# Vision tower on one core: where the weights of two quantised feed-forwards are prepared, how their maxima are taken, and how their tails are ordered

**Trace summary.** One profiled execution on the slowest core, in us unless ns is written; L12 is line 12 of the kernel. 1 busy time (PEld: TensorE's weight loads), 2 busy tenths in 40 slices (PEclk: granted clock), 3 DMA queues, 4 the chain that ended last, 5 costly groups with the idle time before them and its releaser, 6 DMA issues. The chain is left out here.

```text
span 1208.7 us, 25544 instructions
## 1 busy us (share of the span) xinstructions
PE 949.4 (79%) x10022; PEld 725.7 (60%) x10022; DVE 590.1 (49%) x1279; ACT 470.0 (39%) x893; POOL 350.1 (29%) x447
## 2 busy tenths in 40 slices
PE   4899745399999699769965699997179999987462
PEld 4788614277777566558855366664167877875231
DVE  3556647556665288735634122111354454432484
ACT  2254355265555297635520122221014333322750
POOL 0213223534442000021330244442353554322012
PEclk9999767689999788889975699999588999767575
DMA  5200020100000100000029422232300000000001
GB/s 182 94 2 3 2 109 1 74 1 2 0 1 1 42 1 1 0 6 3 3 60 411 155 50 44 44 44 26 118 2 2 2 3 2 3 2 1 1 0 41
DMA packets 20540, 46.55 MB, mean 39 GB/s; under 512 B 4319, under 2 KB 14335, under 8 KB 18766
## 3 DMA queue, kind: packets, MB, share of 16 engines
q1 hardware_dynamic: 15246, 37.93, 8.8%
q0 software_dynamic: 5184, 7.08, 3.7%
HBM read 37.75 MB, written 7.25 MB: 37 GB/s over the span
## 5 line engine op out<-in xcount | busy, mean ns | idle before, releaser
L2251 PE MATMUL psum<-L2f_EW,weights_even 128*128 x216 | 103.8, 604 | 0.4 <-issue 0.4
L2205 DVE TENSOR_TENSOR weights_even<-psum,weights_even 128x512 f32<-128x512 f32 x27 | 18.7, 692 | 110.5 <-PE psum L2251 110.5
L2051 POOL DMA_INDIRECT expert_sums<-weights_even,L2f_target x27 | 42.7, 1583 | 95.6 <-DVE weights_even L2198 92.6
L951 PE MATMUL psum<-L_cT,weights_odd 128*128 128x222 f32 (+1 forms) x192 | 50.9, 402 | 9.4 <-DVE L_by_sin L855 8.3
L2251 PEld LDWEIGHTS psum<-L2f_EW,weights_even 128*128 128x128 f32 x216 | 37.8, 194 | 28.5 <-issue 28.5
L855 DVE TENSOR_TENSOR L_by_cos<-psum,vectors_odd 128x444 f32<-128x444 f32 (+1 forms) x48 | 26.7, 556 | 55.1 <-PE psum L951 54.8
L1939 PE MATMUL psum<-weights_even,L1f_H 128*111 128x256 f32 x176 | 47.1, 426 | 7.1 <-DVE L1f_H L1870 7.1
L2073 ACT ACTIVATE weights_even<-psum 128x256 f32<-128x256 f32 x27 | 10.4, 386 | 107.8 <-PE psum L2246 107.8
L2280 PE MATMUL psum<-L2f_EW,weights_even 128*128 x216 | 51.1, 379 | 0.8 <-ACT weights_even L2078 0.8
L2280 PEld LDWEIGHTS psum<-L2f_EW,weights_even 128*128 128x128 f32 x216 | 41.0, 190 | 17.6 <-issue 13.4
L384 ACT ACTIVATE L_PT<-psum 101x296 f32<-101x296 f32 x64 | 27.0, 422 | 53.1 <-PE psum L562 53.1
(11 more groups left out here) (382 smaller groups left out, 2546.9 us busy)
## 6 DMA issues: line engine op xcount, KB each, us to landing
L2f_EW<-experts SPq DMA_DIRECT2D x8, 1536.0 KB, 18.9
weights_even<-L_w SPq DMA_DIRECT2D x4, 1024.0 KB
patch_ring<-patches SPq DMA_DIRECT2D x11, 333.0 KB, 3.7
weights_odd<-L_wqkv SPq DMA_DIRECT2D x2, 768.0 KB
out<-X SPq DMA_DIRECT2D x10, 111.0 KB
expert_rows<-X SPq DMA_DIRECT2D x1, 1056.0 KB, 5.2
expert_sums<-X SPq DMA_DIRECT2D x1, 1056.0 KB, 30.3
weights_odd<-L_wo SPq DMA_DIRECT2D x1, 1024.0 KB, 8.3
```

What stands on the lines that cost most here:

```text
L951: mm = nc.tensor.matmul(bank[:, h * NC2:h * NC2 + width(u)], wu[:, (2 * g + h) * 128:(2 * g + h + 1) * 128], cT[:, u % 2, n // 4, 0:width( ...
L2051: nc.gpsimd.indirect_dma_start(sums[:, :], bass.IndirectOffsetOnAxis(ap=target[:, j:j + 1], axis=0), Y[:, j % 2, :], None, compute_op=ALU. ...
L2251: mm = nc.tensor.matmul(core.bank(bank), xsT[:, j % 2, c, :], EW[:, expert[j], first + c * NF:first + (c + 1) * NF], start=c == 0, stop=c ...
```

**Timings so far.**

| what | us |
|---|---|
| median of three runs (lowest, highest) | 1213.61 (1205.13, 1229.32) |
| the profiled execution's own time | 1210.48 |
| its span in the profile | 1208.7 |
| PE busy, share of the span | 949.4 (79%) |
| DVE, ACT, POOL busy | 590.1, 470.0, 350.1 |
| granted TensorE clock, mean | 0.85 of full |
| first quantised feed-forward: first instruction of DVE after the barrier | 155.61 |
| its last norm begins | 218.70 |
| last feed-forward: first instruction of ACT after the barrier | 1120.96 |
| its last store is issued | 1199.13 |

**Reference program.**

```python
def _quant_per_tensor(x):                      # first feed-forward: x, w1, GELU output, w2
    scale = jnp.maximum(jnp.max(jnp.abs(x)), MIN_RANGE) / QP
    return (_ste_round(x / scale), scale)

def _qlinear(x2d, w, b):
    xq, sx = _quant_per_tensor(x2d)
    wq, sw = _quant_per_tensor(w)
    out = jnp.matmul(xq, wq.T) + b[None, :]
    return out * (sw * sx)

def _act_fake_quant(x, clip_factor):           # last feed-forward: x and silu(gate) * up
    scale = jax.nn.sigmoid(clip_factor) * jnp.max(jnp.abs(x)) / QMAX
    return jnp.clip(_ste_round(x / scale), -QMAX - 1.0, QMAX) * scale

def _weight_fake_quant(w):                     # last feed-forward: w_gate, w_up (704x256), w_down
    scale = jnp.max(jnp.abs(w), axis=1, keepdims=True) / QMAX
    return jnp.clip(_ste_round(w / scale), -QMAX - 1.0, QMAX) * scale
```

**Change tried.**

- `Stage.clear` sorts the numbers of the stage's semaphores and clears each unbroken run with one instruction.
- The weights of the first feed-forward are scaled and rounded in the attention before it: their maxima in steps 3 and 4, over the partitions by GpSimd, scaling by ACT in steps 12 to 15, rounding by DVE in steps 13 to 16.
- The weights of the last feed-forward likewise: maxima in steps 5 to 7, scaling by ACT in steps 8 to 13, rounding in steps 10, 12 and 14, transposes by TensorE in five rounds in the last two steps, copied out by DVE. The clip of the weights is left out there, since a weight divided by its row's maximum over 127 can't leave the range.
- The maxima over the partitions inside the two feed-forwards: TensorE transposes the column of row maxima to one row, DVE reduces it, and a product with a row of ones puts the number into all partitions.
- The sigmoids of the clip factors are taken in the embedding; GELU and SiLU are first called at the start of their stages on one column.
- Hidden layers go in steps of 8 and 3 tiles (two banks at once, then one) instead of 4, 4 and 3.
- Tails: the scaled hidden tile goes to a ring of four (HR); in the first feed-forward DVE rounds 8 tiles and ACT 3, seven banks take the products, and the bias enters as a product ahead of them (in place of GpSimd's sum), with the tile's end four tiles behind; in the last one DVE clamps in one instruction, ACT rounds, four banks take the products, the end is three tiles behind, and DVE adds to X instead of GpSimd. The norm of the first eight tiles is ACT's, of the last three DVE's.
- Of the maximum of the last feed-forward's input, ten tiles instead of eight are taken ahead, before the attention's last residual.

The diff, cut to its core:

```diff
     def clear(self):
-        for s in self.all:
-            self.nc.gpsimd.sem_clear(s)
+        numbers = sorted(s.num for s in self.all)
+        first = numbers[0]
+        for n, after_n in zip(numbers, numbers[1:] + [None]):
+            if after_n != n + 1:
+                self.nc.gpsimd.sem_clear(range(first, n + 1))
+                first = after_n
         self.nc.all_engine_barrier()
...
 def pair_attention(core, name, w, mine, next_loads, next_sem, scale, prep=None):
...
+                    if prep and u == 1:
+                        pool.wait_ge(pmax_in, 1)
+                        nc.gpsimd.partition_all_reduce(prep.top[:], prep.peak[:], 128, bass.bass_isa.ReduceOp.max).then_inc(pmax_out, 1)
...
+                    if prep and 12 <= s < 16:
+                        i, part = (s - 12) // 2, prep.quarters[s - 12]
+                        act.wait_ge(p_scales, 1)
+                        nc.scalar.activation(part, part, ACT.Copy, bias=ROUND, scale=prep.inv[:, i:i + 1]).then_inc(p_scaled, 1)
...
+                    if prep and 13 <= s < 17:
+                        dve.wait_ge(p_scaled, s - 12)
+                        nc.vector.tensor_scalar(prep.quantised[s - 13], prep.quarters[s - 13], ROUND, None, ALU.subtract)
...
 def latent_attention(core, w, mine, next_loads, next_sem, scale, prep):
...
+                    if 8 <= s < 14:
+                        act.wait_ge(p_scales, 1)
+                        for part, i in prep.thirds(s - 8):
+                            last = nc.scalar.activation(part, part, ACT.Copy, bias=ROUND, scale=prep.inv[:, i:i + 1])
+                        last.then_inc(p_scaled, 1)
...
+                    if s in (10, 12, 14):
+                        i = (s - 10) // 2
+                        dve.wait_ge(p_scaled, 2 * i + 2)
+                        nc.vector.tensor_scalar(prep.quantised[i][:], prep.natural[i], ROUND, None, ALU.subtract).then_inc(p_quantised, 1)
+                    if s >= NP - 1:
+                        for i, r in enumerate(prep.ROUNDS):
+                            if r[0] == s:
+                                dve.wait_ge(pT_ps, i + 1)
+                                for dst, src in prep.columns(i, core.bank(r[1])):
+                                    last = nc.vector.tensor_copy(dst, src)
+                                last.then_inc(pT_done, 1)
+                dve.wait_ge(norm_done, AHEAD_L3 // 2)
+                maximum_of_x(core, core.maxima[:R, 0:1], 0, AHEAD_L3)
                 residual(NU - 1)
-                dve.wait_ge(norm_done, AHEAD // 2)
-                maximum_of_x(core, core.maxima[:R, 0:1], 0, AHEAD)
...
+    ROUNDS = [(NP - 1, 5, None), (NP, 0, -1), (NP, 1, -1), (NP, 5, 0), (NP, 0, 1)]
...
+                def weights_T(i):
+                    s, b, used = prep.ROUNDS[i]
+                    pe.wait_ge(p_quantised, 3)
+                    if used is None:
+                        pe.wait_ge(turned, NQK * NU)
+                    elif used < 0:
+                        pe.wait_ge(shifted, NP)
+                    else:
+                        pe.wait_ge(pT_done, used + 1)
+                    for dst, src in prep.pieces(i, core.bank(b)):
+                        rows = src.shape[0]
+                        mm = nc.tensor.transpose(dst, src, core.identb[:rows, :rows])
+                    mm.then_inc(pT_ps, 1)
...
 def int8_ffn(core, w, mine, next_loads, next_sem, prep):
...
+                maximum_of_x(core, late[:R], AHEAD, NT)
+                nc.vector.memset(ones[:], 1.0)
+                nc.vector.memset(minus_round[:], -ROUND)
+                dve.drain()
+                nc.vector.tensor_tensor(mx[:R], late[:R], core.maxima[:R, 0:1], ALU.max).then_inc(xmax_in, 1)
+                dve.wait_ge(xmax_ps, 1)
+                nc.vector.tensor_reduce(peak[:1, 0:1], core.bank(1)[:1, 0:R], AX.X, ALU.max).then_inc(xmax_out, 1)
+                dve.wait_ge(xscale_ps, 1)
+                nc.vector.tensor_scalar(s[:, 0:1], spread[:, 0:1], 1e-6, 1.0 / 127.0, ALU.max, ALU.mult)
...
+                for t in range(NT + 4):
+                    if t < NT and t not in ON_ACT:
+                        dve.wait_ge(h_scaled, t + 1)
+                        nc.vector.tensor_scalar(HQ[:, :, t * R:(t + 1) * R], HR[:, t % 4], ROUND, None, ALU.subtract).then_inc(hq_done, 1)
+                    if t >= 4:
+                        finish(dve, t - 4)
+                tail.on_dve(dve, 2)
...
+                for t in range(NT):
+                    after(act, hq_done, len([a for a in on_dve if a <= t - 4]))
+                    nc.scalar.activation(HR[:, t % 4], H[:, :, t * R:(t + 1) * R], ACT.Copy, bias=ROUND, scale=inv[:, 1:2]).then_inc(h_scaled, 1)
+                    if t in ON_ACT:
+                        act.wait_ge(h_scaled, t + 1)
+                        nc.scalar.activation(HQ[:, :, t * R:(t + 1) * R], HR[:, t % 4], ACT.Identity, bias=minus_round[:]).then_inc(hq_on_act, 1)
+                tail.on_act(act, 0)
+                tail.on_act(act, 1)
...
+                nc.tensor.transpose(core.bank(1)[:1, 0:R], mx[:R], core.ident[:R, :R]).then_inc(xmax_ps, 1)
+                pe.wait_ge(xmax_out, 1)
+                nc.tensor.matmul(spread[:, 0:1], ones[:1, :], peak[:1, 0:1], start=True, stop=True).then_inc(xscale_ps, 1)
...
+                def bias(t):
+                    after(pe, y_done, t - 6)
+                    nc.tensor.matmul(y_bank(t), ones[:1, :R], w["L0_b2"][:1, :], start=True, stop=False)
...
 def quantised_glu(core, w, mine, out, prep):
...
+                def clamp(t):
                     dve.wait_ge(h_scaled, t + 1)
-                    clip(H[:, :, sl], HQ[:, :, sl], HQ[:, :, sl]).then_inc(hq_done, 1)
-                    if t >= 2:
-                        finish(dve, t - 2)
+                    V.tensor_scalar(HR[:, t % 4], HR[:, t % 4], ROUND - 128.0, ROUND + 127.0, ALU.max, ALU.min).then_inc(h_clipped, 1)
+
+                def finish(t):
+                    dve.wait_ge(y_ps, t + 1)
+                    V.tensor_tensor(y[:R, t % 2], core.bank(t % 4)[:R, 0:D], rowd[:R], ALU.mult).then_inc(y_read, 1)
+                    dve.drain()
+                    V.tensor_tensor(X[:R, t, :], X[:R, t, :], y[:R, t % 2], ALU.add)
+                    for g, (t0, k) in enumerate(GROUPS):
+                        if t == t0 + k - 1:
+                            tail.stats(g)
+
+                for t in range(NT + 3):
+                    if t < NT:
+                        clamp(t)
+                    if t >= 3:
+                        finish(t - 3)
+                tail.on_dve(dve, 2)
...
+                scale_h(0)
+                scale_h(1)
                 for t in range(NT):
+                    if t + 2 < NT:
+                        scale_h(t + 2)
+                    whole_h(t)
+                    if t == 8:
+                        tail.on_act(act, 0)
+                tail.on_act(act, 1)
```

More of the change, by code:

```diff
@@ L1425, in pool, with __init__ @@
             self.pool_group(pool, g)
+AHEAD, AHEAD_L3 = 8, 10
+class Int8Weights:
+    def __init__(self, stack, nc, w):
+        sb = lambda n, s, d=F32: stack.enter_context(nc.sbuf_tensor(f"int8_{n}", s, d))
+        self.w1, self.w2 = w["L0_w1"], w["L0_w2"]
+        self.w1q, self.w2q = sb("w1q", [128, 2048], BF16), sb("w2q", [128, 2048], BF16)
+        self.peak, self.top, self.scale, self.inv = (sb(n, [128, 2]) for n in "peak top scale inv".split())
+        parts = [slice(0, 1024), slice(1024, 2048)]
+        self.quarters = [x[:, p] for x in (self.w1, self.w2) for p in parts]
+        self.quantised = [x[:, p] for x in (self.w1q, self.w2q) for p in parts]
@@ new lines, with __init__, peaks, thirds @@
+class GluWeights:
+    I = 704
+    CH = [(c * 128, min(128, 704 - c * 128)) for c in range(-(-704 // 128))]
+    NC = len(CH)
+    ROUNDS = [(NP - 1, 5, None), (NP, 0, -1), (NP, 1, -1), (NP, 5, 0), (NP, 0, 1)]
+    GROUPS_OF = [[("g", 0), ("g", 1)], [("g", 2), ("u", 0)], [("u", 1), ("u", 2)], [("d", 0), ("d", 1)], [("d", 2)]]
+    def __init__(self, stack, nc, w):
+        sb = lambda n, s, d=F32: stack.enter_context(nc.sbuf_tensor(f"glu_{n}", s, d))
+        self.natural = [cols(w["L3_wg"], self.NC, D), cols(w["L3_wu"], self.NC, D), cols(w["L3_wd"], KD, self.I)]
+        self.quantised = [sb("gq", [128, self.NC, D], BF16), sb("uq", [128, self.NC, D], BF16), sb("dq", [128, KD, self.I], BF16)]
+        self.gT, self.uT = sb("gT", [128, KD, self.NC * 128], BF16), sb("uT", [128, KD, self.NC * 128], BF16)
+        self.dT = sb("dT", [128, self.NC, D], BF16)
+        self.peak, self.scale, self.inv = (sb(n, [128, 2 * self.NC + KD]) for n in "peak scale inv".split())
+    def peaks(self, i):
+        first, n = self.NC * i, (self.NC, self.NC, KD)[i]
+        return self.peak[:, first:first + n], self.natural[i]
+    def thirds(self, n):
+        i, half = n // 2, n % 2
+        k = self.natural[i].shape[1] // 2
+        return [(self.natural[i][:, c], self.NC * i + c) for c in range(half * k, half * k + k)]
```

(140 more changed lines are left out.)

515 lines of the change are left out of this document (204 added, 311 removed).

**Effect.** The edit saved 3.2% of the run time.

The changed kernel takes 1170.0 us (median, 1168.43 to 1179.60) against 1212.76 us: the ratio is 0.9684, 95% interval 0.9606 to 0.9763, faster by some 3%.

A forecast was written before the change was run, and what follows sets the result against it. The prediction took serial latency, with no engine full, to bound the nine stage ends and both quantised feed-forwards. It summed 14 + 16 + 17 - 6 = 41 us, so 1213.6 becomes about 1173 us, 1156 to 1193 in 8 of 10.

The forecast's parts named there:

- the wider steps of the first hidden layer: First quantised feed-forward, hidden layer: wider steps shorten it from 14.1 to about 12.5 us.
- the microseconds given back in the attentions: First and last attention: inserted scalings, roundings and transposes with copies, half hidden, lose about 6 us.
- The clears: Nine stage ends: 241 single semaphore clears cost about 17 us, as ranges 2 to 3; 14 us gained.
- The head of the first feed-forward: Barrier to first GELU: 17.3 us fall to about 9, 8 gained.
- a wait of 6.8 us for the partition maximum: First feed-forward's head: 6.8 of 17.3 us wait for the partition maximum; transpose, row maximum and product should take 2.
- The 3 us that the prediction gave to w1 and a table load: First feed-forward's head: 3 of the 17.3 us before the first GELU go to w1 and a table load.
- The head of the last feed-forward: Barrier to first SiLU: 22.2 us, mostly weight scaling, clipping and transposing, fall to about 11.5; 10.5 gained.
- The last feed-forward's hidden layer: Last feed-forward: the 21-us hidden phase is VectorE-bound and falls by 1.5 us.
- The second maxima: Both quantised feed-forwards: the second maximum costs 0.7 us more in the first, the maximum 0.8 in the last.
- The tails: First feed-forward's tail falls from 31 to some 23 us with seven banks and no GpSimd sum; the last's gains 6.
- The feared other side: Attentions and tails: inserted work delays them, TensorE's clock falls, 35 us return: 1210 us, no change; within 2% 0.11.
- The terms of the first feed-forward: First feed-forward: gains in head, hidden layer and tail, less the second maximum's cost, put together at 16 us.

**Why the prediction was right in its sum, and where its terms were off.**

The change was forecast to take 1173 us and took 1170.0, against 1212.8: 41 us were forecast, 43 measured, 41 of them in the profiled spans (1208.7 to 1167.8). The cause is serial latency taken out at two kinds of places: 16 us of semaphore clears at the stage ends, and 26 us inside the two quantised feed-forwards (64.6 to 52.1 and 85.5 to 72.2 us), where the maximum no longer waits for GpSimd, the weights lie ready, and the tails wait for GpSimd's sums no more. Runs that changed one thing alone show it for the clears, for GpSimd's maxima and for the weights of the last feed-forward; for the tails it is read from the trace. The two attentions and the untouched stages together changed the span by only 1 us. But two of the steps that the sum was made of failed, the wider steps of the first hidden layer and the microseconds given back in the attentions.

A feed-forward has four parts here: the head, from the barrier to the first GELU or SiLU; the hidden layer, up to the reduction over all of its maxima; the second maximum, up to the first scaling of the tail; and the tail, up to the next barrier.

1. *The clears, forecast to give 14 us.* Right, and a little too small: GpSimd's 241 single clears held all engines for 17.6 us over nine stage ends, 13 range clears hold them for 1.4, where 2 to 3 were to remain. Range clears put alone into the kernel before made it 18 us faster (1212.3 to 1194.2, ratio 0.987, interval 0.982 to 0.992), 16 of them at the stage ends.

2. *The head of the first feed-forward, forecast to fall to 9 us.* It fell from 17.4 to 9.4. But the reason given, a wait of 6.8 us for the partition maximum, missed what the wait was: the reduction takes 0.38 us; the time lies between the MODIFY_POOL_CONFIG on GpSimd's sequencer and the first reduction (155.60 to 163.45 us; 1121.26 to 1127.11 in the last feed-forward). With GpSimd's reductions put back into the changed kernel the heads grew by 6.8 and 4.1 us, while the second maxima, for which GpSimd had been set up long before, took 1.1 us, less than the 2.8 and 2.0 of transpose and product. The Trainium skill's page "GPSIMD Engine Reference", section 2.1, puts the first call of a freshly loaded kernel (a routine of GpSimd) at about 6 us: the last feed-forward agrees with 5.9; in the first, where the next weights were being loaded meanwhile, it was 7.9. In the changed kernel transpose, reduction and product take 1.5 us: VectorE joins the row maxima at 155.41 us and reads the number on all partitions at 156.94. Section 4 of the same page of the Trainium skill calls GpSimd the only option for a reduction over partitions; here the other engines did it, and the measurement decides. The 3 us that the prediction gave to w1 and a table load do not stand in the rows that it named for them, but the trace bears them out: 1.99 us of scaling and 1.28 of table load on ScalarE. And 0.9 us of the gain only moved: two of the six copies of the transposed input are now made inside the hidden layer. The head of the last feed-forward, forecast to fall from 22.2 to 11.5 us, fell to 12.5.

3. *Wider steps, forecast to shorten the first hidden layer from 14.1 to 12.5 us.* This step failed: the part grew from 14.7 to 15.9 us. ScalarE's work did shrink, from 14.1 to 13.6 us with the 0.9 us of copies in it, but ScalarE, which never stood idle in this phase before, now stands idle for 1.7 us of it, most of that at the start, where it waits for TensorE (0.86 us before the third GELU). A step of eight tiles fills two banks, so two steps are in flight where there were four, and TensorE had the last tiles' transposes to do between the steps. A part of it is the clock: TensorE's granted clock rose from 1.2 to 2.4 GHz 3.1 us after the first GELU, and 1.9 us after it in the kernel before; in two other runs with the same first feed-forward it did so after 1.2 and 2.0 us, and ScalarE stood idle for 0.8 and 1.2 us. How the rest divides between banks and transposes was not run by itself. The last feed-forward's hidden layer, where VectorE is busy for most of the time (20.2 of 22.5 us before), fell by 0.5 us where 1.5 was forecast.

4. *The second maxima, forecast to cost 0.7 and 0.8 us more.* In the last feed-forward 0.8; in the first 1.5, because the bias products for the tail stand ahead of the spreading product in TensorE's order: VectorE waited 1.52 us for it.

5. *The tails, forecast to win 8 and 6 us.* They won 7.2 and 3.8. In the kernel before, GpSimd's first sum after the reduction came 7 us late (188.32 to 195.40), and VectorE waited 3.8 us for it; the changed tails use GpSimd for the norm's small columns only. The distance between the rounding of a tile and its end (four tiles in the first tail, three in the last) matters little: with two tiles the tails took 23.8 and 38.2 us against 24.0 and 36.9. How the rest divides among the ring, the banks and ACT's share of the rounding was not separated. In the last tail a tile follows the other every 1.48 us on ACT, which scales and rounds it, and every 1.63 us on TensorE, whose granted clock was 0.50 there before and after. The first product now starts 3.1 us into that tail (2.0 before), and 1.4 us of the gain were lost after the last store was issued (8.6 us to the last arrival, 7.3 before).

6. *Six microseconds given back in the attentions.* This step failed, by the whole term, which was a count of inserted operations, half of them taken as hidden, with no measured price: both together came out 2.6 us shorter. The insertions are cheap: ScalarE and VectorE had room (busy for 78 and 118 of the last attention's 250 us). Without them the last attention took 248.9 us in place of 250.3, but that is one execution of each, and the changed attention took 248.3 to 255.1 us over four executions. Compared at like clocks, the changed one took 248.3 us at 0.88 and 254.1 and 255.1 at 0.85, the one of the kernel before 246.8 at 0.88 and 253.9 at 0.84: by estimate from these, the change costs the last attention 1 to 2 us. The first took 109.7 us in two executions before and 106.7 to 110.7 in six after; no cost shows. That the two together came out shorter is TensorE's clock, which differs between executions of the same code. The feared other side, inserted work that lowers the clock, did not come: the granted clock of the last attention was 0.84 and 0.88 in the two executions before, 0.85 to 0.88 in the four after.

So the sum came out because the clears and the attentions, taken too low by 2 and 9 us, made up for the feed-forwards, taken too high by 7, and for 4 us that the untouched stages lost. That is luck in part: had the profiled kernel before drawn the attention of 246.8 us, the two attentions would have come out 4.5 us longer and not 2.6 shorter. The terms of the first feed-forward, 8, 1.6, 8 and less 0.7, also add up to 16.9 and not to the 16 that went into the sum.

The weights, which come first in the change's name, are worth 8.0 us in the last feed-forward, less 1 to 2 in the attention: with their preparation put back inside, that feed-forward took 80.2 us in place of 72.2. What those of the first feed-forward are worth was not run by itself. Effects there don't add up: putting GpSimd's maxima back cost the last head 4.1 us, putting its weights back 8.3, yet with both the kernel before was only 9.7 longer there; its ACT scaled weights for 4.3 of the 5.9 us in which GpSimd was being set up.

**What to carry to other kernels.**

Look first at what all engines wait for together: here a barrier's clears cost their full time, and 13 range instructions replaced 241. Before an operation is blamed for a wait, compare its own duration with the idle time ahead of it and look at who ended that: an operation of 0.4 us behind 7 us of "issue" is a set-up, to be paid early, where nobody waits, or avoided, and the way back counts too. Preparation moved into an earlier stage can be nearly free where the trace shows its engine idle within each step (here 1 to 2 us paid for 8.0). And a sum that comes out is no proof of its terms: look at each where it was said to act.

**What the runs showed of the hardware that was not expected.**

GpSimd pays in both directions. Over all runs a partition reduction that followed ordinary operations, and did not wait for its input, started 5.5 to 5.9 us after the MODIFY_POOL_CONFIG in nine cases, and 7.9, 8.9 and 9.1 us after it in three, all at the start of the first feed-forward, while the next stage's weights were being loaded. In the kernel before, the DMA share was 0.88 over that time, and 0.00 over the set-up in the last feed-forward (windows: start and end, length, busy us and instructions of PE, PEld, DVE, ACT and POOL, granted clock, DMA share, GB/s):

```profile
155.60:163.40 7.80, 0.00 (x0) 0.00 (x0) 1.25 (x4) 0.00 (x0) 0.00 (x0) 0.50 0.88 326
1121.30:1127.10 5.80, 0.00 (x0) 0.00 (x0) 1.34 (x4) 5.47 (x13) 0.00 (x0) 0.50 0.00 0
```

That the load is what lengthens it was not tested by itself. On the way back, GpSimd stood idle for 6.8 to 10.6 us before the next ordinary operation, where its input lay ready. Not every MODIFY_POOL_CONFIG costs this: one stands between a memset and an addition in the kernel after (47.94 us), and the addition started 0.07 us behind it. The inserted reduction in the first attention shows both directions where nobody waits for it (POOL's timeline, kernel after):

```profile
111.65 0.37 POOL L353 PARTITION_ALL_REDUCE int_top<-int_peak  x1 [5.75 <-issue]
119.09 0.19 POOL L336 TENSOR_TENSOR L_rs<-L_mv,ln_eps 111x2 f32<-111x2 f32 x1 [7.06 <-issue]
```

TensorE's granted clock moves untouched stages by more than most terms of this study. The second attention, the same instructions in every run, took 184.9 us at a mean granted clock of 0.93 (kernel before), 188.7 at 0.91 (after), and 190.4 at 0.89, 202.1 at 0.82 and 207.5 at 0.79 in other runs; TensorE's busy time rose from 157.7 to 182.4 us and its weight loads' from 123.2 to 145.0, while no other engine's rose by more than 2.5 us. The fastest of them:

```profile
221.97:406.90 184.93, 157.67 (x1430) 123.23 (x1430) 109.46 (x240) 99.04 (x159) 71.64 (x100) 0.93 0.03 13
```

In the slowest, the records show the clock of half speed coming and going all through the stage, 88 us of it in place of some 25; why that execution and not the others is not settled. The Trainium skill's page "TensorE: Matmul & The Clock Gate", part 1, calls the number of matmuls at the lower clock variable between runs of the same kernel; these runs agree, and 23 us between two executions of one stage say how far that can go. A change of 1% or less in a kernel of such stages can't be read from one execution's total; it is read from its own stage, and there from several executions where the clock moves it.
